# Routing of a mixture-of-experts block rebuilt: rows normalized in place, the gate in four column groups, counts summed by chunk on TensorE

**Profiler page.** The page is one execution under the profiler, slowest core; times in us unless marked ns, Lnnn a source line. Parts: engine busy times, 40 slices in busy tenths (PEclk is TensorE's granted clock), DMA queues, the critical chain, the costliest instruction groups (busy, mean ns, idle before and its releaser), DMA issues. The chain is left out here.

```text
span 1702.7 us, 28917 instructions
## 1 busy us (share of the span) xinstructions
PE 1442.6 (85%) x8728; PEld 1165.1 (68%) x8729; DVE 897.4 (53%) x2152; ACT 804.4 (47%) x1673; POOL 907.0 (53%) x751
## 2 busy tenths in 40 slices
PE   5889939999999649999999985488994999999950
PEld 5778839999999514455544543387883999999940
DVE  4575413333333237999999985467541333333322
ACT  3223216666666325555554651332332666666630
POOL 2077745555555426778777774117773555555530
PEclk9999969999999868898899996568997999999985
DMA  5078755555555341011011000507774555555547
GB/s 183 20 246 272 271 158 91 90 91 91 91 90 91 55 126 50 13 62 33 30 63 62 26 25 25 183 24 254 276 269 152 93 90 92 92 89 91 92 79 258
DMA packets 173228, 191.17 MB, mean 112 GB/s; under 512 B 21684, under 2 KB 157844, under 8 KB 173140
## 3 DMA queue, kind: packets, MB, share of 16 engines
q1 hardware_dynamic: 109398, 109.11, 21.0%
q0 software_dynamic: 42336, 59.78, 19.6%
q10 hardware_dynamic: 21408, 21.24, 3.7%
HBM read 96.77 MB, written 93.30 MB: 112 GB/s over the span
## 5 line engine op out<-in xcount | busy, mean ns | idle before, releaser
L807 POOL DMA_INDIRECT sum_scratch<-m_ey,m_esidx x220 | 342.2, 1555 | 352.1 <-DVE m_esidx L857 345.0
L902 PE MATMUL m_eph<-m_exT,m_ew1s 128*128 128x128 f32 x3520 | 431.5, 276 | 0.0
L902 PEld LDWEIGHTS m_eph<-m_exT,m_ew1s 128*128 128x128 f32 x3520 | 412.9, 193 | 0.4 <-issue 0.2
L864 DVE SCALAR_TENSOR_TENSOR m_eaT<-m_eph,m_ew1s,m_ege 128x128 f32<-128x128 f32 x440 | 134.1, 347 | 426.1 <-ACT m_ege L833 426.1
L818 ACT ACTIVATE m_ew1s<-m_w 128x1028 f32 x220 | 233.1, 1059 | 70.2 <-issue 34.5
L833 ACT ACTIVATE m_ege<-m_eph,m_ew1s 128x128 f32<-128x128 f32 x440 | 137.9, 364 | 217.0 <-PE m_eph L902 215.8
L370 POOL DMA_INDIRECT xg_scratch<-m_xg,m_pos x192 | 195.7, 1019 | 58.5 <-issue 58.5
L913 PE MATMUL m_epy<-m_w,m_eaT 128*128 x880 | 226.6, 380 | 0.0
L702 PE MATMUL m_ph<-m_xTs,m_ws1s 128*128 128x512 f32 x768 | 190.1, 408 | 11.8 <-DVE m_aT L551 11.8
L1148 POOL TENSOR_TENSOR t_P<-t_S,t_rT 128x512 f32<-128x512 f32 x128 | 162.2, 1275 | 55.9 <-DVE t_S L1252 42.4
L702 PEld LDWEIGHTS m_ph<-m_xTs,m_ws1s 128*128 128x128 f32 x768 | 151.0, 199 | 45.9 <-DVE m_xTs L539 12.4
(11 more groups left out here) (194 smaller groups left out, 1946.7 us busy)
## 6 DMA issues: line engine op xcount, KB each, us to landing
m_exg<-xg_scratch SPq DMA_DIRECT2D x220, 136.0 KB, 2.3
m_w<-in_fc_wT SPq DMA_DIRECT2D x30, 512.0 KB, 5.1
sum_scratch<-m_xr ACTq DMA_DIRECT2D x16, 512.0 KB, 4.7
sum_scratch<-zero ACTq DMA_DIRECT2D x16, 512.0 KB, 6.3
t_part<-sum_scratch SPq DMA_DIRECT2D x16, 512.0 KB, 5.4
f_part<-sum_scratch SPq DMA_DIRECT2D x16, 512.0 KB, 5.0
m_w<-in_fc_wT SPq DMA_DIRECT2D x30, 256.0 KB, 6.0
m_w<-in_x SPq DMA_DIRECT2D x8, 512.0 KB, 4.8
```

Source lines behind the costliest of these rows:

```text
L807: pool.indirect_dma_start(out=sums_dram[b % 2][:, :], out_offset=bass.IndirectOffsetOnAxis(ap=sidx[b % R][:, 0:1], axis=0), in_=y[b % R][: ...
L864: last = dve.scalar_tensor_tensor(aT[q % 2][:, f, :], ph[q % 2][:, f, :], w1s[q % R][:, b1 + f:b1 + f + 1], ge[q % 2][:, f, :], ALU.add, A ...
L902: last = pe.matmul(ph[q % 2][:, f, :], w1s[q % R][:, k * 2 * F + f * P:k * 2 * F + (f + 1) * P], xT[q % 2][:, k, :], start=k == 0, stop=k ...
```

**Starting point.**

- time, median of 3 runs: 1701.9 us (1699.9 to 1701.96)
- the profiled execution: its own time, and its span: 1704.38 us, 1702.7 us
- busy in the span: TensorE, VectorE, ScalarE, GpSimd: 85%, 53%, 47%, 53%
- DMA traffic in the span: 191.17 MB, mean 112 GB/s
- first routing: 0 to 247 us
- second routing: 1071 to 1308 us

**Computes.**

```python
def ffn(x, ...):                          # 4096 tokens of 256, 15 experts, each token takes 3
    logits = x @ gate_w.T
    scores = softmax(logits)
    topk_w, topk_idx = top_k(scores, 3)
    topk_w = topk_w / (sum(topk_w) + 1e-20)
    comb = zeros((T, E)).at[arange(T)[:, None], topk_idx].add(topk_w)
    h = einsum('td,efd->etf', x, fc1_w) + fc1_b[:, None, :]
    a = gelu(h[..., F:]) * h[..., :F] * geglu_mult[:, None, :]
    y = einsum('etd,te->td', einsum('etf,edf->etd', a, fc2_w) + fc2_b[:, None, :], comb)
    hs = x @ s_fc1_w.T + s_fc1_b          # the shared network, for every token
    ys = (gelu(hs[..., FS:]) * hs[..., :FS] * s_geglu_mult) @ s_fc2_w.T + s_fc2_b
    return y + ys

x = x + 0.5 * ffn(layernorm(x))           # "m1"
x = x + attention(layernorm(x))           # a recurrence over the tokens
x = x + 0.5 * ffn(layernorm(x))           # "m2", with the same weights
```

**Change tried.** x is loaded once, all 8 chunks ahead of use, into the rows that are scattered later, and normalized there, half of each chunk on ScalarE and half on GpSimd. The gate is the stationary operand: four tiles of tokens give their logits in four column groups, ScalarE copies them out, and one transpose brings them back to tokens. The marks of the chosen experts are made chunk by chunk, and TensorE adds them up in PSUM as it goes, ranks and totals together. The positions are placed in three parts and the shares in two, so that the first stores need only the first part. Padding rows are written only in "m1", as zeros; in the experts a table of how many rows of each block are filled sends the others to spare rows. The shared network no longer adds x and no sum is zeroed: the second sum begins as a copy of x in DRAM ("m1") or is the attention's output itself ("m2"). ScalarE, instead of VectorE, takes the shared network's result out of PSUM. The bias parts are split over 16 partitions of 256 elements instead of 128 of 32.

```diff
-                        if c >= 3:
-                            sp.wait_ge(s_norm[(c - 3) % 2], (c - 3) // 2 + 1)
-                        sp.dma_start(xin[c % 3], x_v[:, c * TC:(c + 1) * TC, :]).then_inc(s_x[c % 3], 16)
-
-                    def reload(c):
-                        after(sp, s_out, 16 * c)
-                        sp.dma_start(xr[:, :, :], x_v[:, c * TC:(c + 1) * TC, :]).then_inc(s_xr, 16)
+                        sp.dma_start(xg[:, c * TC:(c + 1) * TC, 0:D], x_v[:, c * TC:(c + 1) * TC, :]).then_inc(s_x[c], 16)
...
+                        sp.wait_ge(s_cst, 9)
+                        sp.dma_start(xg_dram[NF * P:NB * P, :].rearrange("(b p) d -> p b d", p=P),
+                                     bcast(zero[:, :], 1, NB - NF)).then_inc(s_tail, 16)
...
                         for n in range(3):
-                            for src, lo, hi in flat:
-                                sp.dma_start(bias_dram[n, lo:hi].rearrange("(p n) -> p n", p=P),
-                                             bpart[:, n, lo // P:hi // P]).then_inc(s_bout, 16)
-                        sp.wait_ge(s_bout, 6 * 16)
+                            sp.dma_start(bias_dram[n].rearrange("(e d) -> e d", d=D), bpart[:, n, :]).then_inc(s_bout, 16)
...
+                        sp.dma_start(sums[1][0:T, :].rearrange("(p i) d -> p (i d)", p=P),
+                                     x_src.rearrange("(p i) d -> p (i d)", p=P)).then_inc(s_copied, 16)
...
-                            last = pool.tensor_scalar(xg[:, c * TC + i, 0:D], xin[c % 3][:, i, :], rs[p][:, i:i + 1],
+                        for i in range(2, TC):
+                            last = pool.tensor_scalar(xg[:, c * TC + i, 0:D], xg[:, c * TC + i, 0:D], rs[p][:, i:i + 1],
                                                       nb[p][:, i:i + 1], ALU.mult, ALU.add)
-                        last.then_inc(s_norm[p], 1)
+                        last.then_inc(s_normp, 1)
 
...
-                    pool.wait_ge(s_tail, 16)
-                    pool.wait_ge(s_ppos, 1)
-                    for e in range(E):
-                        send(ppos[:, e:e + 1], padrow[:, :])
-                    pool.wait_ge(s_norm[0], NC // 2)
-                    pool.wait_ge(s_norm[1], NC // 2)
-                    pool.wait_ge(s_comb, 1)
-                    pool.wait_ge(s_pos, 1)
-                    for i in range(NT):
-                        for j in range(TOPK):
-                            send(pos[:, j, i:i + 1], xg[:, i, :])
-                    pool.wait_ge(s_scat, 16 * (NT * TOPK + E))
+                    pool.wait_ge(s_normp, NC)
+                    pool.wait_ge(s_norma, NC)
+                    if first:
+                        pool.wait_ge(s_tail, 16)
+                        pool.wait_ge(s_ppos, 1)
+                        for e in range(E):
+                            send(ppos[:, e:e + 1], zero[:, :])
+                    for n, (lo, hi) in enumerate(parts):
+                        pool.wait_ge(s_pos, n + 1)
+                        for i in range(lo, hi):
+                            if i in (0, halves[1][0]):
+                                pool.wait_ge(s_comb, 1 if i == 0 else 2)
+                            for j in range(TOPK):
+                                send(pos[:, j, i:i + 1], xg[:, i, :])
+                    pool.wait_ge(s_scat, 16 * (NT * TOPK + (E if first else 0)))
...
                     def find(c):
+                        cs = slice(c * TC, (c + 1) * TC)
                         dve.wait_ge(s_lg, c + 1)
-                        dve.tensor_copy(logits[:, c * TC:(c + 1) * TC, :], psL[c % 2][:, :, 0:E]).then_inc(s_lgsb, 1)
+                        dve.tensor_copy(logits[:, cs, :],
+                                        psL[c % 2].rearrange("p (i e) -> p i e", e=GE)[:, :, 0:E]).then_inc(s_lgsb, 1)
                         dve.wait_ge(s_lgsb, c + 1)
                         for i in range(c * TC, (c + 1) * TC):
                             last = dve.max(top[:, i, :], logits[:, i, :])
                         ch.link(last)
                         for i in range(c * TC, (c + 1) * TC):
                             last = dve.max_index(topi[:, i, :], top[:, i, :], logits[:, i, :])
-                        if c == NC - 1:
-                            ch.link(last)
-
-                    def ws1_low():
-                        dve.wait_ge(s_whi, 1)
-                        dve.tensor_tensor(ws1s[:, 1, :, :], ws1[:, :, :], ws1s[:, 0, :, :].bitcast(FP32),
-                                          ALU.subtract).then_inc(s_wlo, 1)
+                        ch.link(last)
+                        if c == 0:
+                            dve.wait_ge(s_iota, 5)
+                        ch.link(dve.tensor_tensor(
+                            hot[:, :, cs, :], bcast(bcast(iota_e[:, :], 1, TC), 1, TOPK),
+                            bcast(topi[:, cs, 0:TOPK].rearrange("p i j -> p j i"), 3, E), ALU.is_equal))
+                        ch.link(dve.tensor_tensor(rank[:, cs, :], hot[:, 0, cs, :], hot[:, 1, cs, :], ALU.add))
+                        dve.tensor_tensor(many[:, cs, :], rank[:, cs, :], hot[:, 2, cs, :], ALU.add).then_inc(s_hot, 1)
...
+                    def shares(n):
+                        lo, hi = halves[n]
+                        dve.wait_ge(s_exp, n + 1)
+                        dve.wait_ge(s_hot, hi // TC)
+                        ch.link(dve.tensor_reduce(soft[:, lo:hi], tmp[:, lo:hi, :], AX, ALU.add))
+                        ch.link(dve.tensor_tensor(tmp[:, lo:hi, :], tmp[:, lo:hi, :], many[:, lo:hi, :], ALU.mult))
+                        ch.link(dve.tensor_reduce(mass[:, lo:hi], tmp[:, lo:hi, :], AX, ALU.add))
+                        ch.link(dve.scalar_tensor_tensor(mass[:, lo:hi], soft[:, lo:hi], 1e-20, mass[:, lo:hi], ALU.mult,
+                                                         ALU.add))
+                        ch.link(dve.reciprocal(mass[:, lo:hi], mass[:, lo:hi]))
+                        dve.scalar_tensor_tensor(xg[:, lo:hi, D + 1:RW], tmp[:, lo:hi, :], 0.5,
+                                                 bcast(mass[:, lo:hi], 2, E), ALU.mult, ALU.mult).then_inc(s_comb, 1)
...
                     def count():
-                        dve.wait_ge(s_rank, 1)
-                        ch.link(dve.tensor_copy(tot[:, :, :], ptot[:, :].rearrange("p (i e) -> p e i", e=E)))
-                        ch.link(dve.tensor_tensor_scan(inc[:, :, :].rearrange("p e i -> p (e i)"),
-                                                       keep[:, :, :].rearrange("p e i -> p (e i)"),
-                                                       tot[:, :, :].rearrange("p e i -> p (e i)"), 0.0, ALU.mult,
-                                                       ALU.add))
-                        ch.link(dve.tensor_scalar(nblk_i[:, :], inc[:, :, NT - 1], float(P - 1), None, ALU.add))
+                        dve.wait_ge(s_rank, NC)
+                        ch.link(dve.tensor_scalar(nblk_i[:, :], prank[:, NT * E:], float(P - 1), None, ALU.add))
                         ch.link(dve.tensor_scalar(nblk_i[:, :], nblk_i[:, :], 7, None, ALU.arith_shift_right))
                         ch.link(dve.tensor_copy(nblk[:, :], nblk_i[:, :]))
                         ch.link(dve.tensor_tensor_scan(endb[:, :], one_e[:, :], nblk[:, :], 0.0, ALU.mult, ALU.add))
                         ch.link(dve.tensor_tensor(off[:, :], endb[:, :], nblk[:, :], ALU.subtract))
...
+                    def place(n):
+                        lo, hi = parts[n]
+                        ch.link(dve.scalar_tensor_tensor(
+                            rank[:, lo:hi, :], bcast(off[:, :], 1, hi - lo), float(P),
+                            prank[:, lo * E:hi * E].rearrange("p (i e) -> p i e", e=E), ALU.mult, ALU.add))
+                        ch.link(dve.tensor_tensor(hot[:, :, lo:hi, :], hot[:, :, lo:hi, :],
+                                                  bcast(rank[:, lo:hi, :], 1, TOPK), ALU.mult))
+                        ch.link(dve.tensor_reduce(posf[:, :, lo:hi], hot[:, :, lo:hi, :], AX, ALU.add))
+                        dve.tensor_copy(pos[:, :, lo:hi], posf[:, :, lo:hi]).then_inc(s_pos, 1)
...
+                    def fill():
+                        ch.link(dve.scalar_tensor_tensor(end_row[:, :], off[:, :], float(P), prank[:, NT * E:], ALU.mult,
+                                                         ALU.add))
+                        ch.link(dve.tensor_tensor(past[:, 0:NB, :], bcast(iota_r[:, :], 2, E),
+                                                  bcast(end_row[:, :], 1, NB), ALU.is_ge))
+                        ch.link(dve.tensor_reduce(ended[:, :], past[:, 0:NB, :], AX, ALU.add))
+                        ch.link(dve.scalar_tensor_tensor(filled[:, :], block_expert[:, 1:1 + NB], 1.0, ended[:, :],
+                                                         ALU.add, ALU.subtract))
+                        dve.scalar_tensor_tensor(spare_row[:, :], filled[:, :], 1.0,
```

(191 more changed lines are left out.)

188 lines of the change are left out of this document (73 added, 115 removed).

**Forecast.** Stores ended each routing before; after the change TensorE's shared network was to bind. First routing 10 to 20 us earlier, second 6 to 16, other stages unchanged, together about 28 us: 1674 us, 8 times in 10 between 1652 and 1696.

**Outcome.** Run time went down by 2.3%.

The kernel takes 1663.8 us (median of 4 runs, 1659.7 to 1666.0) against 1701.8 us before: a ratio of 0.977, with a 95% interval of 0.976 to 0.979, or 38 us less. The profiled execution took 1659.68 us and spans 1658.0 us. It is the fastest of the four, and the profiled execution of before (1704.38 us) was slower than that kernel's median, so the stages of the two traces differ by 45 us rather than 38.

What follows compares the result with a forecast made beforehand.

Steps and rivals of the forecast that it cites:

- the stall that the forecast named: Among the shared network's first products: ScalarE's 8.2 us stall, ended by "remote", should go with fewer, wider stores.
- then TensorE binds: End of both routings: with the last store some 20 and 28 us earlier, TensorE's shared network sets the end.
- 12 us behind the last store: End of a routing before the change: the first experts' blocks are loaded 12 us after the last store.
- about 6 us behind the shared network's last sum: After the shared network's last product: the halving copy and its store add about 6 us, as sum and store did.
- Its 6 to 16 us for the second routing: Second routing: claimed to end 6 to 16 us earlier.
- the 1 to 13 us that it takes off the shared network: Shared network: products start 5 us earlier to 7 later, and some 8 us less work among the first products.
- 10 to 20 were forecast: First routing: claimed to end 10 to 20 us earlier.
- not 20: First routing's stores: the last one expected some 20 us earlier, as positions come with fewer VectorE steps.
- the forecast range: Whole kernel: 1652 to 1696 us, held 8 times in 10, around 1674 us.
- Forecast at 6 to 7 us a chunk: New chunk loop: transposes, copy, gate products, copy and normalization follow one another on alternating engines, 6 to 7 us a chunk.
- the forecast's 5 us earlier to 7 later: Start of the shared network's first products after the chunk loop: between 5 us earlier and 7 later.
- some 8 us less in either routing: Shared network's first products: the stall should go and the first chunk's table work shrinks, some 8 us in either routing.

**Why the gain was larger than forecast.**

The forecast was 28 us less, and 38 us came, 45 in the traces of the two kernels. Its direction and its main mechanism held: what ended a routing was the chain from the chunk loop over the positions to GpSimd's indirect stores, and the change starts that chain earlier.

**The main cause.** Before the change both routings ended with GpSimd's stores: the experts' first load followed 12.0 us after the last store's issue, while the shared network, by an estimate, would have let them start 15 to 17 us earlier. Timeline of the kernel before, the shared network's last sum in the second routing and the store of zeros behind it:

```profile
1287.98 1.23 DVE L534 SCALAR_TENSOR_TENSOR m_xr<-m_py,m_xr 128x1024 f32<-128x1024 f32 x1 [6.48 <-PE m_py L702]
...
1289.65 0.58 ACTq L613 DMA_DIRECT2D sum_scratch<-zero  x1
```

The estimate adds 4.4 us, which the changed kernel took from the last result to the next stage, to the two sums (226.1 and 1288.0 us). The stores of zeros behind them landed at 232.9 and 1295.4 us, 2 to 3 us after that, which leaves 12 to 14 us. After the change, the first padding store of the first routing leaves at 63.7 us instead of 87.2, the pace of the stores is unchanged (126.2 us for the 96 token stores), and that routing is 24.2 us shorter. The second is 20.9 us shorter, since its stores start 15 us earlier and the 15 padding stores are gone; its last store leaves 34 us earlier, and the shared network ends it.

**What the 24 us of the first routing consist of.** With the new bias layout alone in the old kernel, the first routing got 8.95 us shorter, so a third of it is the stall that the forecast named (8.2 us of ScalarE ahead of the first Gelus). With the old order of the position work put back into the changed kernel, it got 9.5 us longer. The other 6 us are the difference: VectorE is through with the last chunk's experts at 59.8 instead of 64.4 us, and counts need fewer steps. These are parts of one chain measured in different kernels, so their sum is good to a microsecond or so.

**The step that failed: "then TensorE binds" in both routings.** The forecast named 12 us behind the last store and about 6 us behind the shared network's last sum, but did not set the two against each other: its own numbers for the first routing before, 235.0 + 12 and 226.1 + 6, lie 15 us apart. Its 6 to 16 us for the second routing, less the 1 to 13 us that it takes off the shared network, leave only 3 to 5 us of such slack (an estimate from its terms). Measured, the tail of the stores is 12.0 us from the last issue to the next stage, in each of the eight routings that ended with them, in five kernels. The shared network's tail is 4.4 us. By these two numbers the first routing of the changed kernel still ends with its stores (210.8 + 12.0 = 222.8 us, against 213.3 + 4.4 = 217.7), and the second with TensorE (1257.9 + 4.4 = 1262.3, against 1237.1 + 12.0 = 1249.1). With the padding stores put back into the second routing it grew by 5.3 us and ended 12.0 us after the last store, so the two ends change places as the numbers say.

This also moves the gain. The second routing gained 20.9 us where 6 to 16 were forecast: 5.6 are the shared network's own, 2.5 of start and 3.1 of length, and the other 15 are slack. The first gained 24.2 where 10 to 20 were forecast, because its stores came 24 us earlier, not 20, and nothing else held it back. The middles of the two ranges add up to 26 us, not to the 28 of the forecast. So 1663.8 us fell inside the forecast range although the wrong chain was named for the first routing.

**The chunk loop.** Forecast at 6 to 7 us a chunk, as a serial chain between engines; it is such a chain, but takes 5.5 us, and 4.2 to 4.8 us where the transposes take 1.09 instead of 1.97 us. The forecast gave the gate products no size of their own: in four column groups they take 1.08 us a chunk, where they took 3.46 before. Timeline of the kernel before:

```profile
51.03 3.46 PE L688 MATMUL m_py<-gate,m_w 128*128 128x32 f32 x16
```

Yet the shared network started only 2.5 us earlier, because TensorE then waited 5.2 and 2.7 us for VectorE's marks of the last two chunks. The start lies within the forecast's 5 us earlier to 7 later.

**The work among the first products.** The forecast was some 8 us less in either routing, and it leaves open whether the stall is in them. From its first products to its last result the shared network takes 153.1 us instead of 163.3 in the first routing, stall included, and 152.5 instead of 155.6 in the second, so in the second it saved far less. From its first products to the second layer of its first chunk it takes 21.5 instead of 37.9 us in the first routing and 22.4 instead of 30.1 in the second. But from there to the second layer of the second chunk it takes 23.1 instead of 17.1 and 21.5 instead of 18.6 us, so 6.0 and 2.9 us come back. There TensorE waits for VectorE, which has the table of filled rows to make. Timeline of the changed kernel, that table's two long steps, then the VectorE step that they hold up and TensorE's wait for it:

```profile
95.19 1.88 DVE L500 TENSOR_TENSOR m_w<-m_w,m_end_row 128x1650 f32<-128x1650 f32 x1
97.11 1.87 DVE L502 TENSOR_REDUCE m_w<-m_w 128x110 f32<-128x1650 f32 x1
...
99.52 0.74 DVE L547 SCALAR_TENSOR_TENSOR m_aT<-m_ph,m_bs,m_ge 128x512 f32<-128x512 f32 x1
...
100.31 4.62 PE L722 MATMUL m_ph<-m_xTs,m_ws1s 128*128 128x512 f32 x12 [2.72 <-DVE m_aT L547]
```

**What shows no gain.** The kernel moves 17 MB less (174.3 instead of 191.2 MB), mainly by leaving out the zeros and the second load of x. Neither the pace of the stores nor the stages behind the routings show a gain from it: experts, attention and last stage together take 1219.4 us instead of 1219.0. This part was not run alone.

**What stays open.** Why the medians differ by 38 us where the traces differ by 45. The unchanged attention took 476.7 us in this trace and 482.0 us in those of two variants of the changed kernel, so it is a place where executions differ. The mean granted clock was 0.917 in the profiled execution of the changed kernel and 0.909 to 0.912 in its three slower ones, which have no trace; that this made the difference is not shown.

**What to carry to other kernels.**

Where two chains run side by side to a barrier, add to each its own tail, measured from its last record to the first one behind the barrier; the last indirect stores of a routing landed 2.5 to 3.8 us after their issue here (medians of the last nine or ten, in three routings that ended with them), the next stage came 12.0 us after it, and the difference decided which chain a change pays on. Work that starts a long queue of stores should stand ahead of work that feeds an engine with slack: moving the counts and positions by one chunk's products was worth 9.5 us in the first routing. And a saving is worth only the distance to the next chain: the padding stores of the second routing moved its last store by 18.5 us and its end by 5.3.

**What the runs showed of the hardware.**

- GpSimd's indirect stores leave 12.0 us between the issue of the last one and the next stage (eight times, 11.97 to 12.05 us), though the DMA engines are idle for most of it. The Trainium skill, "Perfetto Trace Analysis", section "DMA Instruction — SWDGE (GPSIMD)", says that such a record ends when the descriptors are made, not when the data has moved; the traces agree that the end of the record (1 us after the issue) is not the end of the store, which landed 2.5 to 3.8 us after it. The moving is not what lasts, either. Stretches of the kernel before, the last two columns being the DMA share and GB/s:

```profile
235.00:239.00 4.00, 0.00 (x0) 0.00 (x0) 0.00 (x0) 0.00 (x0) 0.96 (x1) 0.50 0.19 70
239.00:243.00 4.00, 0.00 (x0) 0.00 (x0) 0.00 (x0) 0.00 (x0) 0.00 (x0) 0.50 0.00 0
243.00:247.00 4.00, 0.00 (x0) 0.00 (x0) 0.00 (x0) 0.00 (x0) 0.00 (x0) 0.50 0.00 0
```

  What GpSimd does in these 8 us is in no record, and was not tried.
- Six bias stores, 24 KB in all in runs of 60 and 4 bytes, took 24.9 us until the load behind them; as three stores in runs of 512 bytes they took 2.3 us. ScalarE and VectorE, which wait for none of them, stood still until they were through (resuming at 75.5 and 75.4 us, the load at 75.7 us), and did not with the wider rows (that Gelu then waited 0.20 us, for TensorE). The Trainium skill, "DMA: Bandwidth & Descriptors", section "Specifications", puts the least transfer for full rate at 512 bytes and has the DMA engine read, modify and write below it; the two layouts agree in direction. How the stores held the two engines is not shown. Timeline of VectorE in the kernel before:

```profile
75.44 0.66 DVE L446 TENSOR_TENSOR m_w<-m_w 128x480 bf16<-128x480 f32 x1 [7.73 <-remote]
```

- With 32 gate columns as the stationary operand and the four token tiles in four column groups, the same 8 products (fp32, 128 x 128 by 32 columns) take 1.08 us instead of 3.46, next to transposes of 1.97 us in both kernels; where the transposes take 1.09 us they take 0.64.
